# One-hots of a graph kernel's adjacency build: pair-major or lane-major storage

## The diff under test

The high one-hots (`q` and `u`) of a tile are stored lane by lane (32 lanes, each of 64 pairs of one word) instead of pair by pair (64 pairs, each of 32 lanes). A moving operand is then 32 runs of four bytes, 256 bytes apart, and all 128 columns are read instead of 125; a pair takes 128 instead of 125 words of its PSUM bank. The low one-hots keep their layout.

```diff
--- before.py
+++ after.py
@@ -181,9 +181,11 @@
         work8 = sb("work", [P, 2, 2, PAIRS, P], U8)
         work = work8[:, :, :, :, :].rearrange("p a b n c -> p (a b n c)").bitcast(F32)
         lanes = lambda which: work8[:, which].rearrange("p b n c -> p b (n c)").bitcast(I32).rearrange("p b (n c) -> p b n c", c=HL)
-        low_lanes, high_lanes = lanes(0), lanes(1)
+        low_lanes = lanes(0)
+        high_lanes = work8[:, 1].rearrange("p b n c -> p b (n c)").bitcast(I32).rearrange("p b (c n) -> p b c n", c=HL)
         oh8 = lambda which: work8[:, which].rearrange("p b n c -> p b (n c)").bitcast(F8W).rearrange("p b (n c) -> p b n c", c=P)
-        oh_low, oh_high = oh8(0), oh8(1)
+        oh_low = oh8(0)
+        oh_high = work8[:, 1].rearrange("p b n c -> p b (n c)").bitcast(F8W).rearrange("p b (l n c) -> p b l n c", l=HL, c=4)
         hn = 2 * GR * P // 2
         hist_low = work[:, 0:hn].bitcast(F16).rearrange("p (b i c e) -> p b i c e", b=2, c=P, e=2)
         hist_high = work[:, hn:hn + 2 * GR * M2 // 2].bitcast(F16).rearrange("p (b i c e) -> p b i c e", b=2, c=M2, e=2)
@@ -387,8 +389,8 @@
                         free_banks(g - 4)
                     for i in range(GP):
                         n = (g - j * TG8) * GP + i
-                        ins = pe.matmul(B[:, 2 * (g % 4) + i // 4, (i % 4) * HQ:(i % 4 + 1) * HQ],
-                                        oh_low[:, buf, n, :], oh_high[:, buf, n, 0:HQ], start=True, stop=True)
+                        ins = pe.matmul(B[:, 2 * (g % 4) + i // 4, (i % 4) * P:(i % 4 + 1) * P],
+                                        oh_low[:, buf, n, :], oh_high[:, buf, :, n, :], start=True, stop=True)
                     ins.then_inc(s["ps_ready"], 1)
 
             turn_slots(0)
@@ -686,7 +688,7 @@
                     act.wait_ge(s["tile_stored%d" % (j % 2)], j // 2 * 16)
                 for g in range(j * TG8, j * TG8 + groups_of(j)):
                     act.wait_ge(s["ps_ready"], g + 1)
-                    made = B[:, 2 * (g % 4):2 * (g % 4) + 2, 0:4 * HQ].rearrange("p h (i x) -> p x h i", i=4)
+                    made = B[:, 2 * (g % 4):2 * (g % 4) + 2, :].rearrange("p h (i x) -> p x h i", i=4)
                     at = slice((g - j * TG8) * GP, (g - j * TG8 + 1) * GP)
                     if act_takes(g):
                         act.activation(au16[:, j, :, at].rearrange("p q (h i) -> p q h i", h=2), made[:, K * Q:HQ], ACT.Copy,
@@ -998,14 +1000,14 @@
             def all_out(j, g):
 
                 dve.wait_ge(s["typed_out"], g + 1)
-                made = B[:, 2 * (g % 4):2 * (g % 4) + 2, 0:4 * HQ].rearrange("p h (i x) -> p x h i", i=4)
+                made = B[:, 2 * (g % 4):2 * (g % 4) + 2, :].rearrange("p h (i x) -> p x h i", i=4)
                 at = slice((g - j * TG8) * GP, (g - j * TG8 + 1) * GP)
                 dve.tensor_scalar(au16[:, j, :, at].rearrange("p q (h i) -> p q h i", h=2), made[:, K * Q:HQ], 64.0, None,
                                   ALU.mult).then_inc(s["all_out"], 1)
 
             low_r = low_lanes.rearrange("p b n (r i) -> p b i r n", r=LREP)
-            q_r = high_lanes[:, :, :, 0:QL].rearrange("p b n (r i) -> p b i r n", r=QREP)
-            u_r = high_lanes[:, :, :, QL:QL + UL].rearrange("p b n i -> p b i n")
+            q_r = high_lanes[:, :, 0:QL, :].rearrange("p b (r i) n -> p b i r n", r=QREP)
+            u_r = high_lanes[:, :, QL:QL + UL, :]
             bits = lambda a, j: a[:, j, :].bitcast(F32)
 
             def tile_hots(j):
```

## The computation

```python
def _sage_conv(x, src, dst, W_l, b_l, W_r):
    agg = jax.ops.segment_sum(x[src], dst, num_segments=N_NODES)
    cnt = jax.ops.segment_sum(jnp.ones_like(dst, dtype=x.dtype), dst, num_segments=N_NODES)
    mean = agg / jnp.maximum(cnt, 1.0)[:, None]
    out = mean @ W_l.T + b_l + x @ W_r.T
    nrm = jnp.sqrt(jnp.sum(out * out, axis=-1, keepdims=True))
    return out / jnp.maximum(nrm, EPS_NORM)
...
for _ in range(STEPS):
    t = jnp.einsum('nd,kod->kno', h, W_et) + b_et[:, None, :]
    msg = t[etypes, src]
    a = jax.ops.segment_sum(msg, dst, num_segments=n_nodes)
    h = _gru_cell(a, h, W_ih, b_ih, W_hh, b_hh)
```

## The kernel as it stood

| what | value |
|---|---|
| time, median of 3 runs | 1574.39 us (1573.98 to 1575.67) |
| the profiled execution: its own time, its span | 1574.92 us, 1573.1 us |
| TensorE busy, share of the span | 1355.0 us, 86% |
| VectorE busy | 615.0 us, 39% |
| ScalarE busy | 379.5 us, 24% |
| L390, matmuls of the build, 1568 | 147.7 us busy, 273 ns each |
| L1024, low one-hots, 200 | 113.4 us busy, 706 ns each |
| L1030, q one-hots, 125 | 79.5 us busy, 746 ns each |
| L1036, u one-hots, 175 | median 274 ns each |
| L694, typed evictions, 196 | 159.4 us busy, 840 ns each |
| L1003, untyped evictions of VectorE, 147 | 55.7 us busy, 379 ns each |
| 120 to 150 us: VectorE and GpSimd busy | 30.00 us and 29.76 us |
| 200 to 250 us: TensorE, VectorE, ScalarE busy; granted clock | 29.18, 44.80, 36.44 us; 0.70 |
| DMA pieces of the chain: `inv_dram`, then a tile's store | 14.44 us from 174.31, 12.01 us from 192.30 |

### Its profile

One profiled execution on the slowest core, in us unless ns is written; L12 is line 12 of the kernel. 1 busy time (PEld: TensorE's weight loads), 2 busy tenths in 40 slices (PEclk: granted clock), 3 DMA queues, 4 the chain that ended last, 5 costly groups with the idle time before them and its releaser, 6 DMA issues.

```text
span 1573.1 us, 21351 instructions
## 1 busy us (share of the span) xinstructions
PE 1355.0 (86%) x8007; PEld 801.5 (51%) x8007; DVE 615.0 (39%) x1683; ACT 379.5 (24%) x761; POOL 70.9 (5%) x61
## 2 busy tenths in 40 slices
PE   1244656689999699999999899999998999999996
PEld 1233545554444365555555555555555555555553
DVE  5899979948676411111111211111112111111113
ACT  0344667732213411111111111111112111111111
POOL 3418000000000000000000000000000000000000
PEclk9855867789999699999999999999999999999997
DMA  6122554430100143333331333333332333333301
GB/s 211 55 84 89 178 236 191 187 126 1 41 1 0 47 192 124 125 125 126 122 125 58 125 125 125 125 125 125 125 125 88 135 126 125 122 124 127 122 31 42
DMA packets 25712, 176.46 MB, mean 112 GB/s; under 512 B 5883, under 2 KB 9250, under 8 KB 12738
## 3 DMA queue, kind: packets, MB, share of 16 engines
q1 hardware_dynamic: 24834, 175.01, 29.1%
q0 software_dynamic: 832, 0.85, 0.3%
HBM read 129.92 MB, written 45.93 MB: 112 GB/s over the span
## 4 chain that ended last, share of the span: by engine, by line
PE 75%; DVE 19%; DMA 2%; ACT 2%; SPq 1%; issue 1%; DVEq 0%; ACTq 0%
PE banks L551 51%; DVE d_work L1024 6%; DVE d_work L1030 4%; PE banks L566 4%; PE banks L511 4%; PE banks L512 4%; PE banks L574 2%; PE banks L575 2%; DVE d_wide L1003 2%; DVE d_work L1036 1%; PE banks L577 1%; PE banks L576 1%; DMA d_inv_dram<-d_inv_any 1%; DMA adj<-d_blk 1%; PE banks L450 1%
## 5 line engine op out<-in xcount | busy, mean ns | idle before, releaser
L551 PE MATMUL banks<-d_wide,d_rows 128*128 128x512 fp8e4 (+1 forms) x3750 | 819.4, 376 | 0.9 <-ACT d_wide L762 0.9
L551 PEld LDWEIGHTS banks<-d_wide,d_rows 128*128 128x128 f16 x3750 | 369.1, 99 | 395.5 <-issue 1.1
L390 PE MATMUL banks<-d_work 128*128 128x125 fp8e5 x1568 | 147.7, 273 | 132.7 <-DVE d_wide L1003 79.9
L1219 DVE SCALAR_TENSOR_TENSOR d_work<-banks,d_bias,d_work 128x128 f32<-128x128 f32 (+1 forms) x75 | 26.1, 348 | 497.8 <-ACT d_work L820 497.8
L390 PEld LDWEIGHTS banks<-d_work 128*128 128x128 fp8e5 x1568 | 130.2, 126 | 150.7 <-issue 67.1
L694 ACT ACTIVATE d_blk<-banks 128x800 uint16<-128x800 f32 x196 | 159.4, 840 | 114.6 <-PE banks L390 100.6
L819 ACT ACTIVATE d_work<-banks,d_brz 128x128 f32<-128x128 f32 (+1 forms) x75 | 27.4, 365 | 533.8 <-PE banks L577 533.8
L1024 DVE SCALAR_TENSOR_TENSOR d_work<-d_wide 128x256 int32<-128x256 bf16 x200 | 113.4, 706 | 0.2
L1211 DVE SCALAR_TENSOR_TENSOR d_blk<-banks,d_blk 128x128 f32 x72 | 21.0, 292 | 236.3 <-ACT d_blk L808 236.3
L566 PE MATMUL banks<-d_wide,d_w 128*128 128x128 f32 (+1 forms) x600 | 80.5, 278 | 0.0
L808 ACT ACTIVATE d_blk<-banks 128x128 f32 x72 | 20.0, 277 | 248.5 <-PE banks L559 248.5
(11 more groups left out here) (194 smaller groups left out, 1007.6 us busy)
## 6 DMA issues: line engine op xcount, KB each, us to landing
d_wide<-adj SPq DMA_DIRECT2D x73, 1600.0 KB, 6.8
adj<-d_blk SPq DMA_DIRECT2D x25, 1600.0 KB, 5.3
shifted<-d_blk SPq DMA_DIRECT2D x8, 408.0 KB, 4.3
d_blk<-d_inv_dram SPq DMA_DIRECT2D x2, 1600.0 KB, 9.6
out<-d_xr SPq DMA_DIRECT2D x6, 256.0 KB
d_w<-weights SPq DMA_DIRECT2D x1, 1088.0 KB
d_blk<-dst_r SPq DMA_DIRECT2D x2, 408.0 KB, 4.4
d_rows<-shifted,d_row_at POOLq DMA_INDIRECT x26, 2.5
```

The source lines that it names most:

```text
L390: ins = pe.matmul(B[:, 2 * (g % 4) + i // 4, (i % 4) * HQ:(i % 4 + 1) * HQ], oh_low[:, buf, n, :], oh_high[:, buf, n, 0:HQ], start=True, s ...
L551: ins = pe.matmul(B[:, bank, 0:K * few], part[:, q, :], a4[:, q, :, 0:few], start=q == 0 and part is hi, stop=q == last_q and part is lo)
```

## A guess before measuring

The prediction took VectorE to bound the build: q saves 1.15 us and u 0.35 us a tile, and 21 tiles at 1.5 us give 32 us. It forecast 1544 us, range 1532 to 1575.

## Measured

The kernel now needs 0.85% less time.

| | before | after |
|---|---|---|
| time, median of 4 runs | 1574.66 us | 1561.87 us (1558.75 to 1562.68) |
| ratio to before | | 0.9915, 95% interval 0.9897 to 0.9932 |
| the profiled execution: its own time, its span | 1574.92 us, 1573.1 us | 1558.75 us, 1557.0 us |
| VectorE busy | 615.0 us | 598.9 us |
| low one-hots, mean | 706 ns | 664 ns |

The kernel is 12.8 us faster, 0.8%. The profiled execution of after is the fastest of its four runs, so the two spans differ by more, 16.1 us. Of that, 14.9 us are there when the build ends (329.52 against 314.60 us). The means of the one-hots are durations over the whole build and hold the long ones beside GpSimd's work (before, six low ones in 13.26 us from 131.57 us; after, two q ones in 9.27 us from 139.57 us), so they are no measure of the step.

What follows compares the result with a forecast made beforehand.

Steps and rivals of the forecast that it cites:

- VectorE as the bound of the build: Adjacency build, about 47 to 330 us: VectorE bounds it at 8.81 us a tile, and stays the bound closely ahead of ScalarE.
- its scattered words as the cost: VectorE's q and low one-hots: 1.8 ns an element writing 4 bytes every 128, against about 1.06 packed without latency.
- TensorE's reading in 32 runs of four bytes: Build matmuls: reading 128 columns in 32 runs instead of 125 in one should not show; TensorE has 2 us room a tile.
- a PSUM spacing of 512 bytes: Evictions in the build: PSUM reads stepping by 512 instead of 500 bytes were expected not to show.
- The feared halving of the moving rate: Build matmuls: 64 take over 10 us a tile, TensorE becomes the bound, about 1610 us; chance of slower 0.13.
- the gain of a tile: Steady part of the build: packed q and u bring a tile from 8.81 to some 7.3 us, 1.5 us less.
- Five q at about 0.34 save 1.15 us: VectorE in each tile: five packed q one-hots fall from 0.57 to about 0.34 us each, saving 1.15 us.
- Seven u at about 0.09 save 0.35 us: VectorE in each tile: seven packed u one-hots fall from 0.14 to about 0.09 us each, saving 0.35 us.
- The low one-hots were taken as unchanged: VectorE in each tile: the eight low one-hots keep their layout and stay as they are.
- The number of tiles: Whole build: about 21 of the 25 tiles give back 1.5 us each, 32 us in all.
- two tiles at the wait for the stores: Middle of the build: two or so tiles behind the wait for the table's DMA pieces give no gain.
- beside GpSimd's long instructions: Build around 130 us: little changes while GpSimd and VectorE hold each other up.

## Looking back

### Why the prediction was right and wrong

In a tile VectorE writes eight low one-hots of 256 words, five q of 320 and seven u of 64, and moves six groups of results out of PSUM (the evictions). The change packed the writes of q and u; those of low stayed scattered, one word every 128 bytes.

**The measured outcome and its cause.** The kernel became 12.8 us faster, 1574.66 to 1561.87 us, because VectorE, the bound of the build before and after, writes its q one-hots in 0.40 us instead of 0.55 from start to start. That is 0.75 us in each tile. The other instructions took 0.16 us of it back, 0.13 of them the low one-hots, and the tile went from 8.81 to 8.22 us, 0.58 less in the steady part. With VectorE's packed writes alone, TensorE's operands and PSUM spacing left as they were (so that it multiplied wrong columns), the kernel took 1559.0 us (ratio 0.9895), so the gain is wholly VectorE's.

**Right: the bound and the mechanism.** The prediction named VectorE as the bound of the build and its scattered words as the cost. With the instruction repeated while all other engines rested, 256 words 8 bytes apart were written in 0.34 us, the same as packed ones, and words 16, 32 or 128 bytes apart in 0.43 to 0.46 us. With low packed too, the tile fell on to 7.28 us and the kernel to 1538.88 us. The Trainium skill, "Advanced Engine Details and Errata", section "SBUF Cachelines", says that SBUF has lines of 16 bytes and that at least two accesses must fall in one to run at full rate. The step between 8 and 16 bytes agrees.

**Right: TensorE and PSUM.** It expected neither TensorE's reading in 32 runs of four bytes nor a PSUM spacing of 512 bytes to show. A group of eight matmuls took 0.61 us at its fastest after and 0.60 before; the mean of one fell from 273 to 256 ns, while the granted clock was higher (0.84 against 0.72 from 220 to 260 us). Evictions with both spacings took 2.28 us for eight. The feared halving of the moving rate, with a time of 1610 us, didn't come. (Its price was too low as well: twice the 6.2 us of TensorE's 64 matmuls is 12.3 us a tile, 3.5 and not 1.5 us above the 8.81.) What may be left of TensorE's side is 0.13 us a tile (8.22 us, against 8.09 with VectorE's packed writes alone).

**Wrong: the gain of a tile, 1.5 us forecast and 0.58 measured.** This is the step that failed, and it had three faults. From the tile's 1.5 us the prediction made 32 us over 21 tiles; its 1544 us is 2 us off its own sum, 1574 less 32.

- "Five q at about 0.34 save 1.15 us". The 0.34 was 320 elements at 1.06 ns, without the fixed 0.067 us that every packed instruction takes: it is 0.40. The 0.57 it was taken from is the booking of the chain of waits, which gives the end of the writing to q and takes it from the eviction behind; from start to start it was 0.55. So it was 0.75 us. The Trainium skill, "VectorE: DVE Perf Modes", section "The TRN2 errata — SBUF-src ops pay a fixed extra latency per instruction", has 58 cycles and the elements, at 0.96 GHz. By that figure a q would be estimated at 0.394 us, a low at 0.327 and a u at 0.127. Measured alone they took 0.403, 0.336 and 0.136, so the steps agree within 0.01 us.
- "Seven u at about 0.09 save 0.35 us". They saved nothing: from start to start a tile's seven took 0.93 us before and 0.94 after. With 64 elements the fixed part and 1.05 ns an element take 0.13 us, longer than 64 scattered words at 1.7 ns take to be written (0.11). With u scattered again and q packed the kernel took 1559.37 us, with both packed 1559.0 (TensorE's operands as before in both).
- The low one-hots were taken as unchanged. From start to start the eight of a tile took 3.52 us before, 3.66 after, and 3.51 with q and u packed but TensorE's operands and the PSUM spacing left as they were.

**The number of tiles** was put at 21 and was about 24: of the 24 steps from tile to tile 23 gave 0.61 us in the mean, and the last tile's own work came on top. The prediction wrote off two tiles at the wait for the stores, and only one was lost (19.60 us before, 19.86 after). What was gained before the wait brought it forward: the DMA piece of `inv_dram` starts at 168.98 us instead of 174.31. The tile held up most beside GpSimd's long instructions, where little was forecast to change, took 24.98 us before and 24.18 after and so gave 0.80 us. By itself this error would have made the forecast gain too small, so it hid a part of the shortfall in a tile's gain.

**What stays open.** The timed runs gained 12.8 us, the profiled pair 16.1. The profiled execution of after was the fastest of four (1558.75 against 1561.86 to 1562.68 us), and where the 3 us of the others lie no trace shows. That 32 runs of four bytes on TensorE slow the scattered writes of VectorE is argued, not shown. The grounds are 0.13 us a tile in the low one-hots, which went when these were packed as well. But the ratios with and without TensorE's side, 0.9915 and 0.9895, have intervals that overlap, and the wider matmul and the spacing were changed with the runs.

### What to carry to other kernels

Price a VectorE instruction by the step from start to start, as the longer of two: a fixed part plus the elements (here 0.067 us + 1.05 ns an element) and the scattered writing (here 1.7 to 1.8 ns a word, where every word lies 16 bytes or more from the last). This fits the steps measured here; no run looked into why. Packing the output pays only where the second is the longer: about a quarter of the step at 256 and 320 elements here, nothing at 64. When a row has the fast form of an instruction, take its step at the size in question, with the fixed part in it, and check the shares of the chain of waits against starts, since the chain can book the end of one instruction's writing on the wrong side.

### What the runs showed of the hardware

- Words of four bytes 8 bytes apart are written at the packed rate, 0.34 us for 256; at 16 bytes it is 0.45 us, at 32 bytes 0.46, at 128 bytes no worse (0.43).
- The fixed part of an instruction vanishes behind scattered writing: scattered q and low cost 1.7 ns an element with nothing left over, packed ones 1.05 ns and 0.067 us.
- A moving operand in 32 runs of four bytes, 256 bytes apart, was read as fast as one run: at its fastest a group of eight matmuls took 0.61 us in the changed kernel (at 225.55 us) and 0.60 before (at 232.23 us), and the shortest matmul 215 ns against 214.
- While GpSimd works through its long instructions, VectorE nearly stops, before and after. In the changed kernel two low one-hots took 8.59 us from 130.88 us, beside a GpSimd instruction of 8.39 us from 130.41. Packed one-hots were held up like scattered ones: two q ones took 9.27 us from 139.57 us, and 0.94 us at 241.69. That GpSimd is the cause rests on the two falling together; no run moved its work.
